# Graph attention and a mixture of experts on one core: the last tile but one is finished inside the last tile's first layer

## The chip, the cores and the metric

The kernel runs on one core of a Trainium2 chip. The metric is the device time of one execution in microseconds (us); lower is better. Before the change it is 952.95 us, the median of 3 runs (951.86 to 954.28).

## The reference: what is computed

The input `x` is 16 graphs of 512 nodes with 256 features, with one 512 x 512 mask `adj`. Two blocks follow, each with a residual:

```python
x = x + gnn(layernorm(x), W, a, beta, adj)          # graph attention over each graph
x = x + ffn(layernorm(x), Wg, bg, W1, b1, W2, b2)   # mixture of 8 experts, 2 per token

# ffn, per token: the 2 experts with the largest logits, weighted by a softmax over the two
h = x @ W1[e] + b1[e]            # 256 -> 1024
a, g = split(h, 2)
act = silu(a) * g                # 512
y += weight[e] * (act @ W2[e] + b2[e])   # 512 -> 256
```

## The kernel before

The kernel is written by hand for each engine: every engine has its own instruction list, and semaphores tie them together. Nothing is reordered by a scheduler; what is written first is issued first on its engine.

**First stage (to about 375 us).** The 16 graphs go through the attention in a pipeline. For each token the gate picks two experts, and the normalised row is scattered to the region of each expert in `expert_rows`. The change doesn't touch this stage.

**Second stage.** The rows of each expert are worked off in tiles of T = 256 rows; there are NT = 71 tiles, numbered 0 to 70. Even tiles use buffer set s = 0, odd ones s = 1. A tile t goes through these steps:

- `hidden(t)` on TensorE (line 787): the first layer in FA = 4 blocks m, each of 12 matmuls of 256 columns, into bank 2 + m. Each block raises `ag_ps`. Block m has to wait until the same block of the tile before is used up (`act_done`).
- `tile(t)` on ScalarE and VectorE, for each block m: `sil` (ScalarE, line 992), `act` (VectorE, line 1345), `ah` (ScalarE, line 1004, in the function `high`), `al` (VectorE, line 1367, in the function `low`). `ah` and `al` are the high and the low half of the activation in 16 bits. On both engines the `high` or `low` of block m - 1 is written behind the step of block m. VectorE then works out the row weights (`row_weights`).
- `results(t)` on TensorE (line 800): the second layer, 24 matmuls of 256 columns, two row halves j = 0 and 1 of 12 each. It waits for all four `al` of its tile (`al_done`). Each half raises `y_ps`.
- `result(t)` on ScalarE (line 1013) and VectorE (lines 1375 and 1377): scale the half by the row weight, add the bias. Each half raises `y_sb`.
- `add(t)` on GpSimd (line 600): two indirect DMAs, one for each half, add the rows of `ys` to the output in HBM at the token's place. Line 600 issues the DMA; how long it is busy there is the issue, and the rows land later. The first of the two waits until both adds of the tile before have landed (`added`), since two tiles can add to the same token.

The order is staggered by one tile: TensorE does `hidden(t + 1)` before `results(t)`, and ScalarE and VectorE do all of `tile(t + 1)` before `result(t)`. SyncE loads the rows of tile t + 2 when `hidden(t)` is through; the last such load belongs to tile 70. At the end SyncE waits until every add has landed.

Of the kernel before, what the change touches and what calls it, by code (L numbers as in the profile page):

```python
# [45 lines left out]
def build_gat_moe(nc, x, adj, gW, ga, gbeta, Wg, bg, W1, b1, W2, b2, out):  # L46
# [5 lines left out]
    FA = DFF // P  # L52
# [4 lines left out]
    NT = 2 * TOK // T + E - 1  # L57
# [147 lines left out]
    with ExitStack() as ctx:  # L205
# [409 lines left out]
        def _(pe):  # L615
# [156 lines left out]
            pe.matmul(bank[2][:, 0:E], ones16[:, :], macc[:, :], start=True, stop=True).then_inc(cnt_ps, 1)  # L772


            def hidden(t, s, e):

                pe.wait_ge(xs_in[s], 16 * ((t - s) // 2 + 1) if isinstance(t, int) else t * 8 + (16 - 8 * s))
                for m in range(FA):
                    wait(pe, act_done, FA * t - FA + m + 1 if not isinstance(t, int) or t > 0 else 0)
                    for half in range(2):  # L780
                        o = bank[2 + m][:, half * T:(half + 1) * T]
                        f = (half * FA + m) * P
                        terms = [(w1h, 0, 0), (w1h, 0, 1), (w1l, 0, 0)]
                        n_ = 0
                        for w, _, h in terms:
                            for k in range(KC):
                                i_ = pe.matmul(o, w[:, e * KC + k, f:f + P], xsT[s][:, h * KC + k, :],  # L787
                                               start=(n_ == 0), stop=(n_ == 3 * KC - 1))
                                n_ += 1
                    i_.then_inc(ag_ps, 1)  # L790
# [14 lines left out]
            def expert(t):  # L805
                return pe.value_load(tabe[0:1, bass.ds(t, 1)], min_val=0, max_val=E - 1)
# [14 lines left out]
            t = NT - 3  # L821
            hidden(t + 1, 1, expert(t + 1))
            results(t, 0, expert(t))
            hidden(t + 2, 0, expert(t + 2))
            results(t + 1, 1, expert(t + 1))
            results(t + 2, 0, expert(t + 2))


        @block.scalar
        def _(sc):  # L830
# [152 lines left out]
            sc.wait_ge(table, 3)  # L983
            sc.wait_ge(b1t_sb, 2)

            def tile(t, s):
                e = sc.value_load(tabe[0:1, bass.ds(t, 1)], min_val=0, max_val=E - 1)
                for m in range(FA):
                    sc.wait_ge(ag_ps, FA * t + m + 1)
                    wait(sc, act_done, FA * t + m - 1)  # L990
                    sc.nop(nofuse=True)
                    act_(sil[m % 2][:, :], bank[2 + m][:, 0:T], ACT.Silu, bias=b1T[:, bass.ds(e * MT + m, 1)],  # L992
                         scale=1.0 / (SX * SW)).then_inc(sil_done, 1)
                    if m >= 1:
                        high(t, s, m - 1)
                high(t, s, FA - 1)
# [25 lines left out]
            with sc.Fori(2, (NT - 1) // 2) as j:  # L1022
# [1 line left out]
                result(2 * j - 1, 1)  # L1024
                tile(2 * j + 1, 1)
                result(2 * j, 0)
            tile(NT - 1, 0)
            result(NT - 2, 1)
            result(NT - 1, 0)


# [1 line left out]
        def _(ve):  # L1033
# [301 lines left out]
            ve.wait_ge(b2_in, 16)  # L1335


            def tile(t, s):
                e = ve.value_load(tabe[0:1, bass.ds(t, 1)], min_val=0, max_val=E - 1)
                for m in range(FA):  # L1340
                    ve.wait_ge(sil_done, FA * t + m + 1)

                    wait(ve, ah_done, FA * t + m - 1)
                    wait(ve, al_done, FA * t + m - 1)
                    ve.scalar_tensor_tensor(act[m % 2][:, :], bank[2 + m][:, T:2 * T], b1S[:, bass.ds(e * MT + FA + m, 1)],  # L1345
                                            sil[m % 2][:, :], ALU.add, ALU.mult).then_inc(act_done, 1)
                    if m >= 1:
                        low(t, s, m - 1)
                low(t, s, FA - 1)
                row_weights(t, s)  # L1350
# [35 lines left out]
            with ve.Fori(2, (NT - 1) // 2) as j:  # L1386
# [1 line left out]
                result(2 * j - 1, 1)  # L1388
                tile(2 * j + 1, 1)
                result(2 * j, 0)  # L1390
            tile(NT - 1, 0)
            result(NT - 2, 1)
            result(NT - 1, 0)


# [22 lines left out]
```

## Time and profile before

| what | us |
|---|---|
| median of 3 runs | 952.95 |
| the profiled execution's own time | 952.55 |
| its span, first to last instruction | 950.8 |
| first stage, to the first matmul of tile 0 | about 377 |
| first matmul of tile 70 | 926.86 |
| last matmul | 937.23 |
| last add issued | 945.58 |

The profile is one execution. All times of its rows count from the start of its span. The name in front of a duration is the engine: PE is TensorE, ACT ScalarE, DVE VectorE, POOL GpSimd. A matmul row's end is modelled, so several matmuls of 0.27 us overlap, and their starts tell the pace. In brackets stands the idle time of the engine just ahead of the instruction and what ended it.

### The profile page before, as it was taken

To read this page: it belongs to the slowest core of one execution; us is meant where nothing else is said; L and a number is where in the kernel's file an instruction comes from. 1 tells how busy PE (TensorE), PEld (TensorE's weight loads), DVE (VectorE), ACT (ScalarE), POOL (GpSimd) and SP (SyncE) were. 2 spreads that over 40 slices of the span, in tenths; PEclk is the share of its full clock that TensorE was granted. 3 is DMA by queue.
4 is the path that set the end of the run, shared out by engine and by line. 5 is a ranking of instruction groups with operands and counts; after the bars stand their busy time and mean duration, and the time that the engine had idled before them with its cause. 6 is when DMAs were issued, how large, how long until landed. Compare 5 with 4: busy or idle time off the path is not lost. (4 is left out here: it accounts for less than half of the span.)

```text
span 950.8 us, 28434 instructions
## 1 busy us (share of the span) xinstructions
PE 853.4 (90%) x6798; PEld 752.8 (79%) x6799; DVE 673.5 (71%) x2358; ACT 556.8 (59%) x1179; POOL 440.2 (46%) x373
## 2 busy tenths in 40 slices
PE   3588799999999851999999999999999999999994
PEld 3466688888888741888888888888888888888883
DVE  4799989988899943666666666666666666666663
ACT  3788788778778640555555555555555555555552
POOL 4112677667666774133434343434333333333334
PEclk8799999999999965999999999999999999999998
DMA  8932544334433325244444444444444445454552
GB/s 292 325 115 100 190 169 155 122 111 172 156 117 117 140 102 179 47 68 67 67 67 67 66 68 66 69 67 68 67 67 67 67 66 68 66 71 65 71 65 34
DMA packets 137967, 98.03 MB, mean 103 GB/s; under 512 B 101136, under 2 KB 123984, under 8 KB 137808
## 3 DMA queue, kind: packets, MB, share of 16 engines
q1 hardware_dynamic: 110928, 61.75, 24.7%
q0 software_dynamic: 26592, 35.67, 21.4%
q8 instruction: 12, 0.20, 0.1%
q10 hardware_dynamic: 416, 0.26, 0.1%
q14 instruction: 19, 0.16, 0.1%
HBM read 32.33 MB, written 46.70 MB: 83 GB/s over the span
## 5 line engine op out<-in xcount | busy, mean ns | idle before, releaser
L600 POOL DMA_INDIRECT out_dram<-ys,tok x142 | 221.2, 1558 | 355.2 <-DVE ys L1377 320.1
L787 PE MATMUL bank<-xsT,w1h 128*128 128x256 f16 x2272 | 342.7, 274 | 16.7 <-DMA xsT<-expert_rows 16.7
L992 ACT ACTIVATE sil<-bank,b1T 128x256 f32<-128x256 f32 x284 | 134.5, 473 | 216.0 <-PE bank L787 182.9
L787 PEld LDWEIGHTS bank<-xsT,w1h 128*128 x2272 | 223.0, 98 | 43.3 <-issue 16.8
L1345 DVE SCALAR_TENSOR_TENSOR act<-bank,b1S,sil 128x256 f32<-128x256 f32 x284 | 137.3, 484 | 147.7 <-ACT sil L992 135.1
L787 PE MATMUL bank<-xsT,w1l 128*128 128x256 f16 x1136 | 217.8, 274 | 0.0
L585 POOL DMA_INDIRECT expert_rows<-xn,slot x128 | 144.8, 1131 | 47.8 <-issue 39.9
L800 PE MATMUL bank<-w2h,ah 128*128 x568 | 154.8, 273 | 0.0
L800 PE MATMUL bank<-w2l,ah 128*128 x568 | 154.8, 273 | 0.0
L800 PE MATMUL bank<-w2h,al 128*128 x568 | 154.8, 273 | 0.0
L709 PE MATMUL bank<-hs,pT 128*128 128x257 f32 x512 | 129.5, 398 | 10.6 <-DVE zb L1210 10.5
L1004 ACT ACTIVATE ah<-act 128x256 f16<-128x256 f32 x284 | 116.8, 411 | 28.1 <-DVE act L1345 26.8
L1367 DVE SCALAR_TENSOR_TENSOR al<-act,ah 128x256 f16<-128x256 f32 x284 | 118.8, 418 | 11.0 <-ACT ah L1004 6.4
L787 PEld LDWEIGHTS bank<-xsT,w1l 128*128 x1136 | 111.6, 98 | 13.3
L709 PEld LDWEIGHTS bank<-hs,pT 128*128 128x128 f32 x512 | 96.2, 195 | 27.0 <-issue 11.7
L1013 ACT ACTIVATE ys<-bank,wout 128x256 f32<-128x256 f32 x142 | 66.1, 465 | 40.6 <-PE bank L800 40.6
L677 PE MATMUL bank<-wxc,xT 128*128 128x258 f32 x256 | 66.7, 406 | 18.6 <-ACT xT L899 9.7
L677 PEld LDWEIGHTS bank<-wxc,xT 128*128 128x128 f32 x256 | 49.8, 201 | 30.2 <-ACT xT L899 11.3
L1377 DVE SCALAR_TENSOR_TENSOR ys<-b2b,wrow,ys 128x256 f32<-128x256 f32 x142 | 62.6, 482 | 10.1 <-issue 6.8
L959 ACT ACTIVATE at_s<-bank,hs 128x512 f32<-128x512 f32 x64 | 44.0, 693 | 30.6 <-DVE rmax L1198 27.6
L800 PEld LDWEIGHTS bank<-w2h,ah 128*128 128x128 f16 x568 | 55.6, 98 | 6.4
L800 PEld LDWEIGHTS bank<-w2h,al 128*128 128x128 f16 x568 | 55.6, 98 | 6.4
(135 smaller groups left out, 1067.8 us busy)
## 6 DMA issues: line engine op xcount, KB each, us to landing
xt<-in_x_dram SPq DMA_DIRECT2D x16, 512.0 KB, 5.3
xr<-in_x_dram SPq DMA_DIRECT2D x16, 512.0 KB, 3.6
out_dram<-xr SPq DMA_DIRECT2D x16, 512.0 KB
w1h<-in_L_ffn_W_dram SPq DMA_DIRECT2D x7, 512.0 KB, 7.9
w1l<-in_L_ffn_W_dram SPq DMA_DIRECT2D x7, 512.0 KB, 4.2
expert_rows<-pad SPq DMA_DIRECT2D x9, 260.0 KB, 2.8
out_dram<-ys,tok POOLq DMA_INDIRECT x142, 3.8
expert_rows<-xn,slot POOLq DMA_INDIRECT x128
```

The lines of the kernel that those rows point to most:

```text
L585: pool.indirect_dma_start(out=rows_d, out_offset=bass.IndirectOffsetOnAxis(ap=slot[s][:, k * NI + n:k * NI + n + 1], axis=0), in_=xn2[s][: ...
L600: pool.indirect_dma_start(out=acc_d, out_offset=bass.IndirectOffsetOnAxis(ap=tok[s][:, j:j + 1], axis=0), in_=ys[s][:, j, :], in_offset=No ...
L677: i_ = pe.matmul(bank[3 + n % 2][:, 0:C + 2], xT[:, k, n * P:(n + 1) * P], wxc[:, k, :], start=(k == 0), stop=(k == KC - 1))
L709: i_ = pe.matmul(bank[7][:, 0:C + 1], pT[i % 2][:, j, :], hs[s][:, j, 2:C + 3], start=(j == 0), stop=(j == NI - 1))
L787: i_ = pe.matmul(o, w[:, e * KC + k, f:f + P], xsT[s][:, h * KC + k, :], start=(n_ == 0), stop=(n_ == 3 * KC - 1))
L800: i_ = pe.matmul(bank[y_bank(s, j)][:, 0:C], a[s][:, k, j * P:(j + 1) * P], w[:, e * KF + k, :], start=(n_ == 0), stop=(n_ == 3 * KF - 1))
L992: act_(sil[m % 2][:, :], bank[2 + m][:, 0:T], ACT.Silu, bias=b1T[:, bass.ds(e * MT + m, 1)], scale=1.0 / (SX * SW)).then_inc(sil_done, 1)
L1004: act_(ah[s][:, m, :], act[m % 2][:, :], ACT.Copy, scale=SA / (SX * SW)).then_inc(ah_done, 1)
L1013: act_(ys[s][:, j, :], bank[y_bank(s, j)][:, 0:C], ACT.Identity, scale=wout[s][:, j:j + 1]).then_inc(yb_done, 1)
L1345: ve.scalar_tensor_tensor(act[m % 2][:, :], bank[2 + m][:, T:2 * T], b1S[:, bass.ds(e * MT + FA + m, 1)], sil[m % 2][:, :], ALU.add, ALU.m ...
L1367: ve.scalar_tensor_tensor(al[s][:, m, :], act[m % 2][:, :], SA / (SX * SW), ah[s][:, m, :], ALU.mult, ALU.subtract).then_inc(al_done, 1)
L1377: ve.scalar_tensor_tensor(ys[s][:, j, :], b2b[:, bass.ds(e, 1), :][:, 0, :], wrow[s][:, j:j + 1], ys[s][:, j, :], ALU.mult, ALU.add).then_ ...
```

## The change

In the last tile alone (tile 70), the result of tile 69 is taken from its place behind the whole tile and put between the first two and the last two blocks of the first layer, on TensorE, ScalarE and VectorE. The diff adds an argument for it to `hidden` and to the two functions `tile`:

```diff
--- before.py
+++ after.py
@@ -772,10 +772,11 @@
             pe.matmul(bank[2][:, 0:E], ones16[:, :], macc[:, :], start=True, stop=True).then_inc(cnt_ps, 1)
 
 
-            def hidden(t, s, e):
-
-                pe.wait_ge(xs_in[s], 16 * ((t - s) // 2 + 1) if isinstance(t, int) else t * 8 + (16 - 8 * s))
-                for m in range(FA):
+            def hidden(t, s, e, blocks=range(FA)):
+
+                if 0 in blocks:
+                    pe.wait_ge(xs_in[s], 16 * ((t - s) // 2 + 1) if isinstance(t, int) else t * 8 + (16 - 8 * s))
+                for m in blocks:
                     wait(pe, act_done, FA * t - FA + m + 1 if not isinstance(t, int) or t > 0 else 0)
                     for half in range(2):
                         o = bank[2 + m][:, half * T:(half + 1) * T]
@@ -821,8 +822,9 @@
             t = NT - 3
             hidden(t + 1, 1, expert(t + 1))
             results(t, 0, expert(t))
-            hidden(t + 2, 0, expert(t + 2))
+            hidden(t + 2, 0, expert(t + 2), range(FA // 2))
             results(t + 1, 1, expert(t + 1))
+            hidden(t + 2, 0, expert(t + 2), range(FA // 2, FA))
             results(t + 2, 0, expert(t + 2))
 
 
@@ -983,9 +985,11 @@
             sc.wait_ge(table, 3)
             sc.wait_ge(b1t_sb, 2)
 
-            def tile(t, s):
+            def tile(t, s, between=False):
                 e = sc.value_load(tabe[0:1, bass.ds(t, 1)], min_val=0, max_val=E - 1)
                 for m in range(FA):
+                    if between and m == FA // 2:
+                        result(t - 1, 1 - s)
                     sc.wait_ge(ag_ps, FA * t + m + 1)
                     wait(sc, act_done, FA * t + m - 1)
                     sc.nop(nofuse=True)
@@ -1024,8 +1028,7 @@
                 result(2 * j - 1, 1)
                 tile(2 * j + 1, 1)
                 result(2 * j, 0)
-            tile(NT - 1, 0)
-            result(NT - 2, 1)
+            tile(NT - 1, 0, between=True)
             result(NT - 1, 0)
 
 
@@ -1335,9 +1338,11 @@
             ve.wait_ge(b2_in, 16)
 
 
-            def tile(t, s):
+            def tile(t, s, between=False):
                 e = ve.value_load(tabe[0:1, bass.ds(t, 1)], min_val=0, max_val=E - 1)
                 for m in range(FA):
+                    if between and m == FA // 2:
+                        result(t - 1, 1 - s)
                     ve.wait_ge(sil_done, FA * t + m + 1)
 
                     wait(ve, ah_done, FA * t + m - 1)
@@ -1388,8 +1393,7 @@
                 result(2 * j - 1, 1)
                 tile(2 * j + 1, 1)
                 result(2 * j, 0)
-            tile(NT - 1, 0)
-            result(NT - 2, 1)
+            tile(NT - 1, 0, between=True)
             result(NT - 1, 0)
 
 
```

The expert number of tile 70 is now read by TensorE once more from the table `tabe` (a `TENSOR_LOAD` and the instructions behind it). No arithmetic is added or left out, and the loops over tiles 2 to 69 stay as they are. Line numbers grow: 787 becomes 788, 800 becomes 801, 992 becomes 996, 1004 becomes 1008, 1013 becomes 1017, 1345 becomes 1350, 1367 becomes 1372, 1377 becomes 1382; line 600 stays.

TensorE, in the middle of `hidden(70)`: `xsT_140` are the rows of tile 70, `w1h` and `w1l` the weights of the first layer, `ah_147` and `al_149` the activations of tile 69. Before:

```order
L787 MATMUL bank<-xsT_140,w1l 128x256
L787 ISA [waits act_done]
L787 MATMUL bank<-xsT_140,w1h 128x256
L787 ISA
L787 MATMUL bank<-xsT_140,w1h 128x256 x3
```

Now:

```order
L788 MATMUL bank<-xsT_140,w1l 128x256
L807 TENSOR_LOAD tabe
L807 ISA x2
L801 ISA [waits yb_done,al_done]
L801 MATMUL bank<-w2h,ah_147 128x256
```

Behind block m = 1 the second layer of tile 69 begins, where block m = 2 of tile 70 stood.

TensorE, where the second layer of tile 70 begins (`ah_146`, `al_148` are its activations). Before:

```order
L800 MATMUL bank<-w2h,ah_147 128x256
L800 MATMUL bank<-w2l,ah_147 128x256
L800 MATMUL bank<-w2h,al_149 128x256
L806 TENSOR_LOAD tabe
L806 ISA x2
L800 ISA [waits yb_done,al_done]
L800 MATMUL bank<-w2h,ah_146 128x256
```

Now:

```order
L788 MATMUL bank<-xsT_140,w1l 128x256
L788 REGISTER_ALU
L788 MATMUL bank<-xsT_140,w1l 128x256
L807 TENSOR_LOAD tabe
L807 ISA x2
L801 ISA [waits yb_done,al_done]
L801 MATMUL bank<-w2h,ah_146 128x256
```

What stands ahead of the wait for `al_done` was the second layer of tile 69, and is now the last block of the first layer of tile 70 itself.

ScalarE, in tile 70, from the `high` of block 0 on (`ys_151` is the result of tile 69, `ys_150` that of tile 70). Before:

```order
L1004 ACTIVATE ah_146<-act_144 128x256 [waits y_ps,act_done]
L992 ISA [waits ag_ps,act_done]
L992 ACTIVATE sil_142<-bank,b1T 128x256
L1004 ACTIVATE ah_146<-act_145 128x256 [waits act_done]
L992 ISA [waits ag_ps,act_done]
L992 ACTIVATE sil_143<-bank,b1T 128x256
L1004 ACTIVATE ah_146<-act_144 128x256 [waits act_done]
L1004 ACTIVATE ah_146<-act_145 128x256 [waits act_done]
L1013 ACTIVATE ys_151<-bank,wout_162 128x256 [waits y_ps,wout_done,added1]
L1013 ACTIVATE ys_151<-bank,wout_162 128x256 [waits y_ps]
L1013 ACTIVATE ys_150<-bank,wout_161 128x256 [waits y_ps,wout_done,added0]
L1013 ACTIVATE ys_150<-bank,wout_161 128x256 [waits y_ps]
```

Now:

```order
L1008 ACTIVATE ah_146<-act_144 128x256 [waits y_ps,act_done]
L1017 ACTIVATE ys_151<-bank,wout_162 128x256 [waits y_ps,wout_done,added1]
L1017 ACTIVATE ys_151<-bank,wout_162 128x256 [waits y_ps]
L996 ISA [waits ag_ps,act_done]
L996 ACTIVATE sil_142<-bank,b1T 128x256
L1008 ACTIVATE ah_146<-act_145 128x256 [waits act_done]
L996 ISA [waits ag_ps,act_done]
L996 ACTIVATE sil_143<-bank,b1T 128x256
L1008 ACTIVATE ah_146<-act_144 128x256 [waits act_done]
L1008 ACTIVATE ah_146<-act_145 128x256 [waits act_done]
L1017 ACTIVATE ys_150<-bank,wout_161 128x256 [waits y_ps,wout_done,added0]
L1017 ACTIVATE ys_150<-bank,wout_161 128x256 [waits y_ps]
```

The two rows of `ys_151` moved ahead of the last two blocks of tile 70. VectorE's list moves in the same way.

## Rows read from the trace of the kernel before

**Rows 1.** The page: busy time of each engine (share of the span) xinstructions

```profile
PE 853.4 (90%) x6798; PEld 752.8 (79%) x6799; DVE 673.5 (71%) x2358; ACT 556.8 (59%) x1179; POOL 440.2 (46%) x373
```

**Rows 2.** Chain of waits that ended last, from 900 us: start, us, what

```profile
940.75 2.77 issue
...
945.27 1.86 POOLq L205
```

**Rows 3.** Timeline of GpSimd: start, us, instruction, in brackets idle before

```profile
929.45 1.55 POOL L600 DMA_INDIRECT out_dram<-ys,tok  x1 [4.16 <-DVE ys L1377]
931.30 1.55 POOL L600 DMA_INDIRECT out_dram<-ys,tok  x1 [0.30 <-issue]
937.12 1.77 POOL L600 DMA_INDIRECT out_dram<-ys,tok  x1 [4.26 <-DVE ys L1377]
939.19 1.55 POOL L600 DMA_INDIRECT out_dram<-ys,tok  x1 [0.30 <-issue]
943.72 1.55 POOL L600 DMA_INDIRECT out_dram<-ys,tok  x1 [2.98 <-issue]
945.58 1.55 POOL L600 DMA_INDIRECT out_dram<-ys,tok  x1 [0.31 <-issue]
```

**Rows 4.** Line 600, 931 to 932.8 us: the issue, and its start to landing

```profile
L600 POOL DMA_INDIRECT out_dram<-ys,tok x1: 1555/1555/1555, 931.3 to 931.3; - x1
...
DMA to landing us min/median/max: 3.6/3.6/3.6
```

**Rows 5.** The same for the issue at 939.19 (939.1 to 940.7 us)

```profile
DMA to landing us min/median/max: 3.8/3.8/3.8
```

**Rows 6.** Timeline of TensorE, tiles 70, 69 and 70 again

```profile
926.86 0.60 PE L787 MATMUL bank<-xsT,w1h 128*128 128x256 f16 x4
...
931.88 0.38 PE L787 MATMUL bank<-xsT,w1l 128*128 128x256 f16 x2
932.10 0.27 PE L800 MATMUL bank<-w2h,ah 128*128 x1
...
934.72 0.27 PE L800 MATMUL bank<-w2h,ah 128*128 x1
...
937.23 0.27 PE L800 MATMUL bank<-w2h,al 128*128 x1
```

**Rows 7.** Timeline of ScalarE, from the last block of tile 70

```profile
932.46 0.47 ACT L992 ACTIVATE sil<-bank,b1T 128x256 f32<-128x256 f32 x1 [0.53 <-PE bank L787]
...
933.59 0.42 ACT L1004 ACTIVATE ah<-act 128x256 f16<-128x256 f32 x1 [0.36 <-DVE act L1345]
...
936.36 0.47 ACT L1013 ACTIVATE ys<-bank,wout 128x256 f32<-128x256 f32 x1 [0.91 <-PE bank L800]
937.60 0.47 ACT L1013 ACTIVATE ys<-bank,wout 128x256 f32<-128x256 f32 x1 [0.76 <-PE bank L800]
```

**Rows 8.** Timeline of VectorE, tile 69's last block, tile 70's, and the results

```profile
926.18 0.42 DVE L1367 SCALAR_TENSOR_TENSOR al<-act,ah 128x256 f16<-128x256 f32 x1 [0.15 <-ACT ah L1004]
...
934.04 0.43 DVE L1367 SCALAR_TENSOR_TENSOR al<-act,ah 128x256 f16<-128x256 f32 x1 [0.15 <-ACT ah L1004]
...
935.78 0.88 DVE L1377 SCALAR_TENSOR_TENSOR ys<-b2b,wrow,ys 128x256 f32<-128x256 f32 x2
...
936.98 0.48 DVE L1377 SCALAR_TENSOR_TENSOR ys<-b2b,wrow,ys 128x256 f32<-128x256 f32 x1 [0.24 <-ACT ys L1013]
938.10 0.48 DVE L1377 SCALAR_TENSOR_TENSOR ys<-b2b,wrow,ys 128x256 f32<-128x256 f32 x1 [0.64 <-ACT ys L1013]
```

**Rows 9.** Stretches: A:B, us, busy by engine, then TensorE's clock, DMA share, GB/s

```profile
90.29:92.29 2.00, 0.01 (x2) 0.01 (x1) 1.93 (x12) 2.00 (x5) 1.80 (x2) 1.00 0.00 0
...
338.36:340.36 2.00, 0.00 (x1) 0.00 (x0) 2.00 (x2) 1.95 (x3) 1.70 (x2) 1.00 0.19 67
340.36:341.50 1.14, 1.14 (x8) 1.14 (x8) 1.11 (x4) 0.00 (x0) 0.83 (x2) 0.73 0.33 117
```

**Rows 10.** A stretch of the loop, columns as in Rows 9

```profile
894.90:902.70 7.80, 7.80 (x74) 7.00 (x72) 4.93 (x18) 4.03 (x11) 3.11 (x2) 1.00 0.53 72
```

## The prediction

> **What bounds the kernel now.** I read the page first, then the chain of waits at the end of the span, then the timelines of the four engines from 921 us on. The page has TensorE busy for 90% of the span [rows 1]. In the loop it is busy without a gap: all of 7.80 us at a clock of 1.00 [rows 10]. So each tile costs what TensorE takes for it, and the change takes nothing from that: it moves work inside the last tile, and no matmul goes. What it can change is only what comes after TensorE's last dense stretch. The reader should look there for the engine that ends last.
>
> It is not TensorE. Its last matmul starts at 937.23 [rows 6], the span ends at 950.8. Between them the chain of waits has GpSimd alone, and a wait of 2.77 us that it books as issue [rows 2]. GpSimd's timeline tells what that is. The adds of tile 68 start at 929.45 and 931.30, those of tile 69 at 937.12 and 939.19, those of tile 70 at 943.72 and 945.58 [rows 3]. Tile 69's first add waited 4.26 us for VectorE's `ys`, but tile 70's first add did not: its `ys` was done at 936.98 + 0.48 = 937.46 [rows 8], 6.3 us earlier. It waited until tile 69's second add had landed, 3.8 us after its issue at 939.19, thus at 943.0 [rows 5], and started 0.72 us behind that. So the end of the kernel is: `ys` of tile 69, then two rounds of two adds each. The sooner tile 69 reaches GpSimd, the sooner all ends, until something else comes last.
>
> From tile 70's first add to the end of the span it is 950.8 - 943.72 = 7.08 us: 1.86 to the second add, then 5.22 until that has landed and the program closes.
>
> **What the change removes.** On TensorE, block m of the first layer takes (932.10 - 926.86) / 4 = 1.31 us, and a tile's second layer 934.72 - 932.10 = 2.62 us, 1.31 for each half [rows 6]. Tile 69's second layer starts two blocks earlier, at 926.86 + 2.62 = 929.48 in place of 932.10. Its activations don't hold it: the last `al` of tile 69 ended at 926.18 + 0.42 = 926.60 [rows 8]. Its first half ends 0.16 us behind the next start, at 929.48 + 1.31 + 0.16 = 930.95, the second at 932.26 (the 0.16 is 931.88 + 0.38 against the next start 932.10 [rows 6]).
>
> ScalarE takes a half about 0.1 us behind its modelled end (937.60 against 937.23 + 0.27 [rows 6, 7]), VectorE starts 0.62 us behind ScalarE (936.98 against 936.36 [rows 7, 8]) and takes 0.48. So tile 69's first half is in `ys` at 930.95 + 0.1 + 0.62 + 0.48 = 932.15. GpSimd starts an add 0.86 us behind the end of `ys`: before, the first of the two `ys` in the row of 935.78 ended at 936.26, and the add started at 937.12 [rows 3, 8]. That gives 933.0, against 937.12: 4.1 us earlier.
>
> **Where the stall goes.** Most of these 4.1 us can't be used, since now tile 68 is late. Its adds stay where they are, 929.45 and 931.30, for nothing before them moves. The second has landed 3.6 us after its issue, at 934.90 [rows 4]. GpSimd's start behind a landing was 0.72 us. So tile 69's first add starts at 935.62. The other bound takes the whole handover of the end as it was, 943.72 - 939.19 = 4.53 us from second add to next first add: 931.30 + 4.53 = 935.83. I take 935.62, since both parts of it have rows of their own. The gain at this point is 937.12 - 935.62 = 1.50 us.
>
> The second add of tile 69 follows after 1.85 us, as in tile 68, and not after the 2.07 us that tile 69 took before (its first add was busy for 1.77 instead of 1.55 [rows 3]). I take 1.85, as five of the six rows have 1.55, and keep 2.07 as the other bound. So: 937.47. Then the handover of 4.53: tile 70's first add at 942.00, its second at 943.86, the end of the span at 942.00 + 7.08 = 949.08. **The sum is 950.8 - 949.08 = 1.7 us of gain**; with both other bounds it is 1.72 - 0.21 - 0.22 = 1.3 us.
>
> **What it adds: tile 70 comes late to its second layer.** Before, TensorE had tile 69's second layer to do while the last block went through ScalarE and VectorE. This cover is gone. Block m = 3 now ends at 934.72 + 0.16 in place of 932.26, so everything behind it moves by 2.62 us: `sil` from 932.46 to 935.08, `ah` from 933.59 to 936.21, `al` from 934.04 to 936.66, its end from 934.47 to 937.09 [rows 7, 8]. The other queues don't add to that: both engines keep their order, and `ys` of tile 69, now ahead of block 2 on both, is off ScalarE at 932.36 + 0.47 = 932.83, before block 2 is ready there (932.10 + 1.31 + 0.16 + 0.2 = 933.77). So TensorE idles from 934.72 to 937.09, 2.4 us, and a wake-up on top. That wake-up has no row, since TensorE never waits for `al` in the loop. Nearest is ScalarE's start 0.20 us behind a matmul's end (932.46 against 932.26 [rows 6, 7]). I take 0.20; nothing and 0.86, GpSimd's, are the bounds. Tile 70's second layer starts at 937.29, 2.57 us later than before.
>
> That makes `ys` of tile 70 end at 937.46 + 2.57 = 940.03 and 938.58 + 2.57 = 941.15 [rows 8], and with 0.86 GpSimd may start at 940.89 and 942.01. It needs them at 942.00 and 943.86. So the 2.57 us cost nothing, but the cover is thin: 1.1 us for the first half, 1.85 for the second. Beyond that each us of delay costs one. With a wake-up of 0.86 still 0.4 us are left.
>
> The row weights of tile 70 move behind its late `al` too. Before, VectorE needed 935.78 - 934.47 = 1.31 us from there to the first `ys`, tile 69's [rows 8]. Now that is 937.09 + 1.31 = 938.40, before the 939.55 at which ScalarE's half lets VectorE begin. The extra read of the expert number on TensorE lies ahead of work that is queued or waits anyway, and costs nothing; without that cover it would come off the 1.1 us.
>
> At the handover the Trainium skill would have it otherwise. "DMA: Bandwidth & Descriptors", section "Anatomy of one DMA — SWDGE (gpsimd) path", gives about 2.0 us and the bytes over 436 GB/s for such a DMA, with about 0.1 us for the semaphore. For 128 KB that is an estimate of 2.3 us; behind the 1.55 us of the issue row it makes 3.85 us, and the row to landing has 3.8, so the trace agrees as far as the landing. By it the next add would start there, and the row says 0.72 us later; the sum by the page would be 2.8 us of gain, by the row 1.7.
>
> **The rivals.**
>
> *The clock falls while TensorE waits.* TensorE stands idle for about 2.5 us just ahead of its last 24 matmuls. Before, idle stretches of like length went both ways: 2.00 us to 92.29 and the clock stayed at 1.00; 2.00 us to 340.36, and in the 1.14 us behind it the clock was 0.73 [rows 9]. At half clock (1.2 in place of 2.4 GHz) the pace of 0.11 us per matmul doubles, and each half takes 1.31 us more. The first half would be ready for GpSimd at 942.20, 0.2 late; the second at 942.01 + 2.62 = 944.63, where it is needed at 943.86 + 0.2. The second add then starts 0.77 us later, and the gain is about 0.95 us: 952.0. Ahead of the idle stretch that kept its clock TensorE was busy, and it is so here; this speaks for the forecast.
>
> The Trainium skill has this rule in "TensorE: Matmul & The Clock Gate", Part 1: the clock is gated to half when the engine has been idle. By that rule this rival is what happens; the trace has both outcomes.
>
> *GpSimd starts right at a landing.* Tile 69's add would start at 934.90, its second at 936.75, and that would land at 940.55; tile 70 isn't there before 940.89, so the gain is 943.72 - 940.89 = 2.8 us: 950.1. Against it stands the one handover by landing that the stretch has, with its 0.72 us.
>
> *Tile 70's late result takes the place of the wait.* If it is over 1.1 us later than I have it, it sets the end. Places for that: a second layer that starts with an empty queue on TensorE and must be issued with its register instructions; VectorE busy with the row weights. Each of them alone, at up to 1 us over the cover, gives 952.0 to 952.9. At 1.1 + 1.7 = 2.8 us the change does nothing; a TensorE that isn't slowed in its matmuls has no row of that size.
>
> *Slower.* TensorE's program is longer by a table read behind its loop. If its loop came to lie so that each of the 33 passes paid for fetching instructions, each 0.1 us would cost 3.3 us. From 0.05 us per pass the gain is gone; at 0.14 the kernel is slower by over 0.3%. For it speaks only that TensorE has no slack in the loop; against it that the loops hold the same instructions, and that TensorE shows no gap there [rows 10]. At 0.14 us: 955.8.
>
> **How the numbers follow.** The profiled execution took 952.55 us, 0.40 under the median of 952.95. The sum gives 950.85 against its own time, and the same gain off the median 951.25; I give 951.2. Chances: the forecast, 1.3 to 1.7 us of gain, 0.62; the clock 0.14; the late result 0.12; GpSimd right at the landing 0.06; slower 0.04; the rest, 0.02, is spread. The likeliest case's own range is 951.2 to 951.7. The whole range has to take in 950.1 at the one end and the case without any gain at the other, 953.0. What a measurement of this kernel can tell from no change is about 0.3%, 2.9 us. The forecast, the clock and the late result are all within it. Faster by more needs the case of 2.8 us with a little on top, or runs that scatter that way: 0.08. Slower: 0.04 for the loop, 0.01 for scatter.
>
> **What would show it.** In the profile of the changed kernel: tile 69's second layer (line 801) from about 929.5, without a gap ahead of it; its `ys` on VectorE ending near 932.1; tile 69's first add near 935.6, released by a landing and not by `ys`; idle TensorE from 934.9 to 937.3 and a clock of 1.00 behind it; tile 70's first add near 942.0, still by a landing; the span's end near 949.1. I am wrong if tile 70's first add is released by VectorE, if tile 69's add starts before 935 or after 936, if the handover is not about 4.5 us, or if the loop's tiles no longer take what they took.

## The result, and the profile after

The changed kernel takes 950.76 us (median of 17 runs, 948.91 to 952.88), the kernel before 952.74 us in as many runs beside it. The ratio is 0.9978, with a 95% interval of 0.9970 to 0.9985: about 2.0 us faster (1.4 to 2.9 by the interval), against 1.7 forecast, and inside the 0.3% that the prediction took for what can be told from no change. The time itself lies 0.4 us below the 951.2 to 951.7 of the likeliest case and well within the whole range, 950.1 to 953.0.

The profiled execution took 949.11 us with a span of 947.3. That is 3.5 us less than the span before, but only half of it belongs to the change. Tile 70's first matmul starts at 925.11, against 926.86 [rows 6], and TensorE's program up to it is the same. Executions differ by this much ahead of the last tile: over three of the profiles with the loop unchanged the stretch from tile 0's first matmul to tile 70's is 548.9, 550.0 and 550.5 us. So from here on times of the last tile are counted from **its own first matmul (call it t)**. Before, the span ends at t = 950.8 - 926.86 = 23.94; now at 947.3 - 925.11 = 22.19. The change is worth 1.75 us there. Tile 69's first add starts 1.44 us earlier. The other 0.31 us come behind it, 0.22 of them because that add is busy for 1.55 us now and was for 1.77 before [rows 3]. The base of 23.94 is one execution's.

GpSimd's timeline now (start, us, instruction, idle before it and what ended that), which answers to [rows 3]:

```profile
927.70 1.55 POOL L600 DMA_INDIRECT out_dram<-ys,tok  x1 [4.16 <-DVE ys L1382]
929.55 1.55 POOL L600 DMA_INDIRECT out_dram<-ys,tok  x1 [0.30 <-issue]
933.93 1.55 POOL L600 DMA_INDIRECT out_dram<-ys,tok  x1 [2.82 <-DMA out_dram<-ys,tok]
935.78 1.55 POOL L600 DMA_INDIRECT out_dram<-ys,tok  x1 [0.31 <-issue]
940.36 1.55 POOL L600 DMA_INDIRECT out_dram<-ys,tok  x1 [3.02 <-DMA out_dram<-ys,tok]
942.22 1.55 POOL L600 DMA_INDIRECT out_dram<-ys,tok  x1 [0.31 <-issue]
```

Tile 69's first add (933.93, t = 8.82; before t = 10.26) is no longer released by VectorE's `ys` but by a landing, tile 68's. From there on it is the forecast chain: 1.85 us to the second add, 4.58 to tile 70's first, 1.86 to its second, 5.08 to the end. The chain of waits now shows the two landings by name (start, us, what), where before it had an anonymous wait [rows 2]:

```profile
929.55 3.62 DMA out_dram<-ys,tok
...
935.78 3.83 DMA out_dram<-ys,tok
939.65 0.71 issue
```

The landing takes 3.6 and 3.8 us from the issue, as before [rows 4, 5], and GpSimd starts again 0.7 us behind it.

TensorE, the new order, answering to [rows 6]: first layer up to block 1, tile 69's second layer, the rest of the first layer, then tile 70's second layer behind a gap.

```profile
925.11 0.60 PE L788 MATMUL bank<-xsT,w1h 128*128 128x256 f16 x4
...
927.73 0.27 PE L801 MATMUL bank<-w2h,ah 128*128 x1
...
932.75 0.38 PE L788 MATMUL bank<-xsT,w1l 128*128 128x256 f16 x2
935.51 0.39 PE L801 MATMUL bank<-w2h,ah 128*128 x1 [2.38 <-DVE al L1372]
935.70 0.42 PE L801 MATMUL bank<-w2l,ah 128*128 x1
...
938.47 0.42 PE L801 MATMUL bank<-w2h,al 128*128 x1
938.69 0.32 PE L801 MATMUL bank<-w2h,ah 128*128 x1
938.84 0.27 PE L801 MATMUL bank<-w2l,ah 128*128 x1
```

The gap is the forecast one. The matmuls behind it are not: they start 0.21 us apart until 938.69, then 0.11. The stretches show why (A:B, us, busy by engine, then TensorE's clock, DMA share, GB/s):

```profile
933.20:934.00 0.80, 0.00 (x0) 0.00 (x0) 0.30 (x2) 0.66 (x2) 0.07 (x1) 1.00 0.00 0
935.00:936.00 1.00, 0.48 (x3) 0.43 (x4) 0.93 (x7) 0.00 (x0) 0.69 (x2) 0.68 0.00 0
936.00:937.00 1.00, 1.00 (x7) 0.69 (x6) 0.27 (x3) 0.00 (x0) 1.00 (x1) 0.50 1.03 128
938.00:939.00 1.00, 1.00 (x8) 0.74 (x6) 0.00 (x0) 0.47 (x1) 0.00 (x0) 0.62 0.86 107
939.00:940.00 1.00, 0.88 (x9) 0.54 (x6) 0.49 (x1) 0.03 (x1) 0.00 (x0) 1.00 0.09 13
```

The clock was at 1.00 while TensorE had work and in the gap up to 935.00. It had fallen to 0.50, that is 1.2 in place of 2.4 GHz, by the time the second layer began at 935.51, and was back at 1.00 after 15 matmuls. ScalarE and VectorE follow, answering to [rows 7, 8]:

```profile
938.43 0.47 ACT L1017 ACTIVATE ys<-bank,wout 128x256 f32<-128x256 f32 x1 [3.53 <-PE bank L801]
```

```profile
930.01 0.48 DVE L1382 SCALAR_TENSOR_TENSOR ys<-b2b,wrow,ys 128x256 f32<-128x256 f32 x1 [0.25 <-ACT ys L1017]
...
934.93 0.42 DVE L1372 SCALAR_TENSOR_TENSOR al<-act,ah 128x256 f16<-128x256 f32 x1 [0.15 <-ACT ah L1008]
...
939.06 0.49 DVE L1382 SCALAR_TENSOR_TENSOR ys<-b2b,wrow,ys 128x256 f32<-128x256 f32 x1 [2.25 <-ACT ys L1017]
940.48 0.48 DVE L1382 SCALAR_TENSOR_TENSOR ys<-b2b,wrow,ys 128x256 f32<-128x256 f32 x1 [0.94 <-ACT ys L1017]
```

Tile 69's first `ys` is done at 930.49. The last `al` ends at 935.35, t = 10.24, where 937.09 - 926.86 = 10.23 was forecast. The first `ys` of tile 70 ends at 939.55, t = 14.44, where 940.03 - 926.86 = 13.17 was forecast: 1.27 us later. With GpSimd's 0.8 us behind a `ys` that is t = 15.25, and by the landing tile 70's first add starts at t = 15.25 too. The forecast cover of 1.1 us is used up to nothing in this execution, and tile 70's first add is still where the landing lets it start.

### The profile page after: what moved, and what is told of

It reads as the page before. It is cut to its first block, busy times and chain, and to the rows that moved or that the text cites. A ratio compares the mean times of both kernels' runs of the same rounds, so it can differ in the third digit from the quotient of the medians.

```text
span 947.3 us, 28437 instructions
## 1 busy us (share of the span) xinstructions
PE 853.3 (90%) x6798; PEld 752.8 (79%) x6799; DVE 673.5 (71%) x2358; ACT 557.1 (59%) x1179; POOL 439.3 (46%) x373
## 4 chain that ended last, share of the span: by engine, by line
PE 69%; DVE 11%; issue 8%; POOL 4%; ACT 3%; DMA 3%; SPq 1%; DVEq 0%; POOLq 0%; ACTq 0%
PE bank L788 39%; PE bank L801 19%; PE bank L709 5%; PE bank L677 5%; POOL expert_rows L585 3%; DVE at_s L1189 2%; DVE em L1201 2%; DVE st L1171 2%; ACT xn2f L941 1%; DMA w2h<-in_L_ffn_W_dram 1%; DVE xr L1163 1%; DMA out_dram<-ys,tok 1%; DVE st L1042 1%; DVE rinv L1210 1%; PE bank L662 1%
## 5 line engine op out<-in xcount | busy, mean ns | idle before, releaser
L801 PEld LDWEIGHTS bank<-w2l,ah 128*128 128x128 f16 x568 | 55.8, 98 | 6.7
```

The source lines that it names most:

```text
L801: i_ = pe.matmul(bank[y_bank(s, j)][:, 0:C], a[s][:, k, j * P:(j + 1) * P], w[:, e * KF + k, :], start=(n_ == 0), stop=(n_ == 3 * KF - 1))
```

## The experiments

My theory: three rounds of adds, of tiles 68, 69 and 70, each held by the landing of the one before, set the end; tile 70's own result has a cover that the clock can use up. The rivals: TensorE's last stretch sets the end; or the second layer is slow for another reason than its clock. All runs are compared with the kernel before in the same session, of which the medians were 952.7 to 953.7.

| kernel | us, median | ratio to before, 95% interval | 69's first add | 70's first `ys` ends | 70's first add | end |
|---|---|---|---|---|---|---|
| before | 952.74 | | 10.26 | 10.60 | 16.86 | 23.94 |
| changed | 950.76 | 0.9978 (0.9970 to 0.9985) | 8.82 | 14.44 | 15.25 | 22.19 |
| changed, again | 951.41 | 0.9980 (0.9971 to 0.9989) | 8.91 | 13.17 | 15.26 | 22.30 |
| TensorE's part alone | 955.46 | 1.002 (1.001 to 1.003) | 12.88 | 14.40 | 19.33 | 26.41 |
| ScalarE's and VectorE's part alone | 952.95 | 0.9996 (0.9987 to 1.0006) | 8.89 | 15.61 | 16.40 | 23.47 |
| tile 70 adds elsewhere | 951.19 | 0.9978 (0.9968 to 0.9987) | 8.89 | 13.35 | 14.11 | 21.77 |
| the same, TensorE kept busy | 950.50 | 0.9969 (0.9957 to 0.9982) | 8.95 | 13.18 | 13.93 | 21.43 |
| changed, TensorE kept busy | 952.08 | 0.9984 (0.9969 to 0.9999) | 8.96 | 13.18 | 15.37 | 22.44 |
| changed, block by block | 951.17 | 0.9985 (0.9972 to 0.9997) | 9.07 | 12.21 | 15.30 | 22.36 |
| results 68 and 69 moved, block by block | 949.94 | 0.9968 (0.9955 to 0.9982) | 7.61 | 12.29 | 13.93 | 21.11 |
| the same, again | 950.01 | 0.9968 (0.9955 to 0.9981) | 7.55 | 12.30 | 13.92 | 20.93 |
| results 67 to 69 moved, block by block | 949.57 | 0.9969 (0.9956 to 0.9982) | 7.38 | 12.21 | 13.79 | 20.81 |
| each result moved, behind two blocks | 970.72 | 1.0182 (1.0158 to 1.0207) | 7.14 | 12.20 | 13.42 | 20.59 |
| each result moved, behind three blocks | 961.59 | 1.0077 (1.0058 to 1.0097) | 7.89 | 12.21 | 14.32 | 21.48 |

The four columns on the right are t, in us, from one profile each; t = 0 is tile 70's first matmul (where it shows only within a merged row, the first matmul of tile 69's second layer less the 2.62 us of two blocks, or the 3.93 of three). Four profiles with the changed kernel's chain of landings (changed, again, TensorE kept busy, block by block) end between 22.19 and 22.44, so a difference of 0.2 us in this column says nothing.

**TensorE's part alone.** ScalarE and VectorE keep the old order:

```diff
-            tile(NT - 1, 0, between=True)
+            tile(NT - 1, 0)
+            result(NT - 2, 1)
             result(NT - 1, 0)
```

> Only TensorE gets the new order; ScalarE and VectorE keep tile 69's result behind all of tile 70. Times are counted from the first matmul of tile 70, since the stages ahead vary by over 1 us from one execution to the next: before, the span ends at 23.94, in the changed kernel at 22.19. My theory (tile 69's arrival at GpSimd, then two rounds of adds): tile 70's al ends at 10.24 as in the changed kernel, VectorE's first ys of tile 69 comes 1.31 us behind it, ends at 12.0, the first add starts at 12.9, tile 70's at 19.3 to 19.5, the end is at 26.3 to 26.5: 2.4 to 2.6 us later than before, 955.2 us. Rival (the end hangs on when TensorE is through with tile 70, and the place of tile 69's result on the other engines is indifferent): 22.2, as in the changed kernel.

The end is at 26.41, tile 69's first add at 12.88, both as the theory has them. GpSimd's rows:

```profile
939.17 1.55 POOL L600 DMA_INDIRECT out_dram<-ys,tok  x1 [6.88 <-DVE ys L1383]
941.03 1.55 POOL L600 DMA_INDIRECT out_dram<-ys,tok  x1 [0.30 <-DVE ys L1383]
945.62 1.55 POOL L600 DMA_INDIRECT out_dram<-ys,tok  x1 [3.04 <-issue]
```

TensorE did here just what it does in the changed kernel, the gap (2.37 us) and the half clock behind it included, and the kernel is slower than before. So TensorE's own order is not what the gain comes from; when tile 69 reaches GpSimd is.

**ScalarE's and VectorE's part alone.** TensorE keeps the old order:

```diff
-            hidden(t + 2, 0, expert(t + 2), range(FA // 2))
-            results(t + 1, 1, expert(t + 1))
-            hidden(t + 2, 0, expert(t + 2), range(FA // 2, FA))
+            hidden(t + 2, 0, expert(t + 2))
+            results(t + 1, 1, expert(t + 1))
```

> Only ScalarE and VectorE get the new order; TensorE does all four blocks of tile 70 and then tile 69's second layer, as before. Counted from the first matmul of tile 70. Both engines now wait for tile 69's second layer (8.0) before they go on with block 2 of tile 70, so its al ends at about 11.2 and TensorE idles for 3.5 us. Theory (tile 69's first add is held by the landing of tile 68 at 8.8, and tile 70's by whichever is later, the landing at 15.25 or its own ys): ys of tile 70 at 15.4, first add at 16.3, end at 23.2: 0.7 us earlier than before, 1.0 later than the changed kernel; about 951.8 us. Rival (only landings count, the last tile's result has cover enough): 22.2.

Tile 69's first add is at 8.89, as early as with the full change. The profile puts it down to the landing; its own `ys` came at the same moment (935.73 + 0.86 = 936.59, against a start at 936.62). But both engines hold back blocks 2 and 3 of tile 70 behind a result that TensorE delivers late, and TensorE then waits long for the last `al`:

```profile
939.45 0.28 PE L801 MATMUL bank<-w2h,ah 128*128 x1 [3.69 <-DVE al L1371]
939.57 0.36 PE L801 MATMUL bank<-w2l,ah 128*128 x1
939.72 0.42 PE L801 MATMUL bank<-w2h,al 128*128 x1
939.93 0.42 PE L801 MATMUL bank<-w2h,ah 128*128 x1
```

Tile 70's first add starts at 16.40 by its own `ys` (forecast 16.3), and the end is 0.47 us earlier than before (forecast 0.7). The time can't tell it from no change. Here the last tile's own result does set the end: what the rival of a late result describes exists, 1.1 us beyond the landing (938.58 + 3.7 + 0.72 = 943.00, against 944.13).

Most of that is the clock again, which fell at the second matmul. The twelfth matmul, the last of the first half, starts at 941.63; at the full pace of 0.11 us it would start at about 940.65. Then, as an estimate, tile 70's first add starts 0.98 us earlier, at t = 15.4, 0.15 behind the landing, and the end is near 22.5. By this estimate the part of ScalarE and VectorE alone has most of the gain in an execution that keeps its clock, and TensorE's part guards it against one that doesn't. No run with this order and TensorE kept busy was made, so this isn't shown.

**Tile 70 adds elsewhere.** Its adds go to another buffer in HBM and wait for no landing; the output leaves out its rows:

```diff
+    side_d = nc.dram_tensor("side", (TOK + T, C), F32, kind="Internal").ap()
...
-            add(NT - 1, 0, NT // 2)
+            add(NT - 1, 0, 0, acc=side_d)
```

> The changed kernel, but tile 70 adds into another HBM buffer (so its rows are left out of the output) and its first add no longer waits for the landing of tile 69. Counted from the first matmul of tile 70. If in the changed kernel the last tile's own result is as late as the landing (its ys ended at 14.44, and GpSimd started at 15.25; TensorE ran at half clock), nothing moves: first add at 15.2 to 15.3, end at 22.2. If the landing alone held it, with the 1.1 us of cover that I forecast: first add at 14.1, end at 21.1.

The first add starts at 14.11, 1.1 us ahead of where the landing lets it start in the changed kernel: the cover that I had forecast as 1.1. The end, forecast at 21.1, is at 21.77. This says nothing yet about the changed kernel's own profile, because the clock fell at another moment here. TensorE did ten matmuls of the second layer at full pace, then slowed:

```profile
938.62 0.27 PE L802 MATMUL bank<-w2h,ah 128*128 x1
938.73 0.35 PE L802 MATMUL bank<-w2l,ah 128*128 x1
938.88 0.42 PE L802 MATMUL bank<-w2h,al 128*128 x1
939.09 0.42 PE L802 MATMUL bank<-w2h,ah 128*128 x1
```

The first half came in time and the second late, and the second add waits for it (t = 16.47, 0.81 us idle and released by `ys`):

```profile
943.70 1.55 POOL L601 DMA_INDIRECT side<-ys,tok  x1 [0.81 <-DVE ys L1383]
```

**The same, with TensorE kept busy.** Twenty matmuls that nobody uses fill the gap (`yb_done`, which they wait for, counts halves of results read out of their bank; tile 69's are long read by then):

```diff
+            pe.wait_ge(yb_done, JT * (t + 2))
+            for i in range(20):
+                pe.matmul(bank[7][:, T:2 * T], w1h[:, 0, 0:P], xsT[0][:, 0, :], start=True, stop=True)
             results(t + 2, 0, expert(t + 2))
```

> As the one before (tile 70 adds into another buffer and waits for no landing, its rows are left out of the output), and TensorE does 20 further matmuls of 256 columns, whose result nobody uses, while it waits for the last al. Counted from the first matmul of tile 70. Theory (the idle stretch lets the clock fall, and this costs tile 70's first half 1.2 us): the clock stays at 1.00, ys of tile 70 ends at 13.2, the first add starts at 14.0, the end is at 21.0, 1.2 us earlier than the changed kernel. Rival (the second layer is slow behind a wait for another reason, such as its issue from an empty queue): the matmuls take 0.21 us each though the clock is at 1.00, and the end stays at 22.2.

The second layer's matmuls go 0.11 us apart from the first on, behind the same wait for the same `al`:

```profile
936.48 0.28 PE L802 MATMUL bank<-w2h,ah 128*128 x1 [0.20 <-DVE al L1376]
```

In the changed kernel's second execution, below, the pace is the same with nothing in the gap. Their pace behind a wait is therefore a matter of the clock alone, and the rival of a slow issue falls. The first `ys` ends at 13.18 and the first add starts at 13.93, as forecast. The end, at 21.43, is 0.4 us later than I had said: the second add came 2.10 instead of 1.85 us behind the first, and its landing and the close took 5.4 instead of 5.1.

**The changed kernel, with TensorE kept busy.** The same twenty matmuls in the same place, the adds as in the changed kernel.

> The changed kernel with 20 further matmuls of 256 columns on TensorE while it waits for the last al; their result is not used. Nothing else differs, tile 70's first add waits for the landing of tile 69. Counted from the first matmul of tile 70. The clock stays at 1.00 and ys of tile 70 ends at 13.2 instead of 14.4. Theory (the landing sets the end, with 1.1 us of cover over it at full clock and none at half clock): first add of tile 70 at 15.2, end at 22.1, as in the changed kernel within 0.2; 950.8 us. Rival (the half clock costs the changed kernel what it costs TensorE): end at 20.9 to 21.0.

`ys` of tile 70 ends 1.26 us earlier than in the changed kernel's first profile, and its first add doesn't move: 15.37, released by the landing. The end is at 22.44.

```profile
943.33 1.55 POOL L600 DMA_INDIRECT out_dram<-ys,tok  x1 [3.00 <-DMA out_dram<-ys,tok]
```

So in the changed kernel the half clock costs nothing at the end. The median of 952.08 lies above the changed kernel's, with an interval from 0.9969 to 0.9999 that holds its 0.9978.

**Block by block.** The second layer of tile 70 waits for one `al` at a time, within the first row half:

```diff
+                        if early and j == 0:
+                            pe.wait_ge(al_done, FA * t + k + 1)
                         for a, w in ((ah, w2h), (ah, w2l), (al, w2h)):
```

> The changed kernel, but the second layer of tile 70 starts as soon as al of block 0 is there and waits for one more block at a time, instead of for all four first. Counted from the first matmul of tile 70. TensorE's one idle stretch of 2.4 us turns into three, the longest about 1 us; its first half ends near 10.9 instead of 13.2, ys ends near 12.1. Theory (landings set the end): first add of tile 70 at 15.2, end 22.1, the same as the changed kernel. Rival (TensorE's stall or its clock sets it): end at 20.9 or earlier.

The gap of 2.4 us becomes three short ones (the longest 0.80 us idle), the clock stays at 1.00 through the second layer, `ys` ends at 12.21, and the end, 22.36, doesn't move. This and the run before say the same: speeding up tile 70's own result doesn't help while the landings come last.

**Two results moved.** Result 68 goes between the halves of tile 69 as well, on all three engines (the lines show TensorE's part), and tile 70's second layer starts block by block:

```diff
-            hidden(t + 1, 1, expert(t + 1))
+            hidden(t + 1, 1, expert(t + 1), range(FA // 2))
             results(t, 0, expert(t))
+            hidden(t + 1, 1, expert(t + 1), range(FA // 2, FA))
```

> As the one before, and the result of tile 68 too is put between the halves of tile 69's first layer, on all three engines. Counted from the first matmul of tile 70. Theory (a chain of landings from tile 67 on): tile 68's first add is released by the landing of tile 67, at 1.3 instead of 2.6; tile 69's at 7.6 instead of 8.8; tile 70's at 14.0 instead of 15.2, its ys being there since 12.1; end at 20.9: 1.3 us off the changed kernel, 3.0 off the kernel before, about 949.7 us. Rival (tile 69's al is late for its second layer, which TensorE reaches 2.62 us into tile 70 while al ends at 2.4): a gap there, and what is won is lost.

> Results of tiles 68 and 69 between the halves of the next tile's first layer, second layer of tile 70 started block by block: once more, in more rounds, to see whether it is faster than the changed kernel. From the chain of landings 1.1 us less than the changed kernel (end at 21.1, counted from the first matmul of tile 70), 2.8 less than before: ratio to before 0.9970, to the changed kernel 0.999, which these rounds may not tell apart from 1.

Moving the head of the chain moves the end. GpSimd's rows: tile 68's first add is now held by tile 67's landing, at t = 1.04. Before it started at 2.59, by its own `ys`.

```profile
927.53 1.55 POOL L600 DMA_INDIRECT out_dram<-ys,tok  x1 [3.04 <-DMA out_dram<-ys,tok]
...
934.10 1.55 POOL L600 DMA_INDIRECT out_dram<-ys,tok  x1 [3.16 <-DVE ys L1389]
```

Behind the second row the profile names `ys`. But the first `ys` had ended at 932.98, 1.12 us earlier, and tile 68's landing (929.38 + 4.0 us) with GpSimd's 0.72 behind it makes 934.10, so here it was the landing. In the repeat the landing would allow 934.7, `ys` ended at 934.27, and the add started 0.85 behind that, at 935.12: there `ys` came last. With two results moved tile 69's add stands where the one takes over from the other.

The end is at 21.11 and, again, 20.93, 1.1 to 1.4 us off the changed kernel. The medians follow (949.94 and 950.01), but the intervals against before, 0.9955 to 0.9981 and 0.9971 to 0.9989 for the changed kernel in the same session, overlap. Side by side in that session, seven of its eight runs are at or below 950.28, and eleven of the changed kernel's twelve at or above 950.57. So the times point the way that the profiles' last 24 us show, though the two intervals alone don't part them.

**Three results moved.** Result 67 goes between the halves of tile 68 in the same way.

> As the one before, with the result of tile 67 too between the halves of tile 68's first layer. Counted from the first matmul of tile 70. Theory: the landing of tile 68 no longer holds tile 69 (it would let it start at 6.0), its own ys does, at 6.5 to 7.3, because VectorE and ScalarE run late behind the second split; tile 70's first add at 13.1 to 13.7, end at 20.2 to 20.8; ahead of that each further split may cost TensorE 0.1 to 0.5 us, as in the loop, where it was 0.26 per tile. Net 0 to 0.6 us off the one before. Rival (each tile moved forward takes 1.3 us off): end at 19.8 and no gap on TensorE.

The end is at 20.81, 0.1 to 0.3 us ahead of the kernel before it, which one profile can't tell from scatter; tile 69's first add, tile 70's and the end each lie just behind the ranges that I gave. Tile 69's first add at 7.38 is released by VectorE's `ys`, 4.1 us idle before it: the landings have stopped counting there. Moving further tiles has little left to win; with every result moved, the next kernel, the end is at 20.59.

**The changed kernel again.**

> The changed kernel once more, for a second profile and for its time beside the next two. Counted from the first matmul of tile 70: tile 69's first add at 8.8 to 9.1, tile 70's at 15.2 to 15.4, end at 22.1 to 22.4. My theory is that the clock falls at some moment of or behind the idle stretch that differs between executions, so that ys of tile 70 ends anywhere from 13.2 to 14.5, and the end doesn't follow it. Rival: the clock falls at the same place each time, and ys ends at 14.4 again. 950.8 us.

The same program with the same gap, and the clock never fell in its second layer; it is at 1.00 in both stretches:

```profile
938.00 0.28 PE L801 MATMUL bank<-w2h,ah 128*128 x1 [2.38 <-DVE al L1372]
```

```profile
937.90:938.90 1.00, 0.90 (x9) 0.81 (x10) 0.67 (x6) 0.00 (x0) 0.69 (x2) 1.00 0.48 19
938.90:939.90 1.00, 1.00 (x12) 0.90 (x10) 0.39 (x1) 0.24 (x1) 1.00 (x1) 1.00 0.80 111
```

`ys` ends at 13.17, the forecast number, and the end is at 22.30. `ys` is 1.27 us earlier than in the first execution and the end 0.11 later, so the end doesn't follow it.

**Each result moved, in the loop too.** First behind two blocks, then behind three (`FA - 1` in place of `FA // 2`), in both with tile 70's second layer block by block:

```diff
+            def split(t, s):
+                hidden(t + 1, 1 - s, expert(t + 1), range(FA // 2))
+                results(t, s, expert(t))
+                hidden(t + 1, 1 - s, expert(t + 1), range(FA // 2, FA))
```

> As the one before, with the result of each tile between the halves of the next tile's first layer, from tile 3 on, so in the loop as well. Counted from the first matmul of tile 70. Theory: in the loop nothing but the adds' times move (7.86 us per tile is more than the 6.4 of a round of adds), so tile 68's adds are no longer held by a landing; tile 69's first add starts at 6.2 by its ys, tile 70's at 12.9 by its ys or by the landing at 12.6; end at 19.9, 2.3 us off the changed kernel, about 948.6 us. Rival (al is there only 0.2 us before TensorE needs it, and each tile loses a little): each 0.1 us per tile costs 6.8 us in all; slower than the kernel before from 0.06 us on.

> The result of each tile from 2 on stands behind the first three blocks of the next tile's first layer instead of behind two, in the loop as well; the second layer of tile 70 starts block by block. Every list of instructions has as many table reads and waits per tile as in the kernel that lost 17.7 us with the place behind two blocks. Rival A (there the al came too late: it ends 2.4 us into the next tile, where TensorE asks for it at 2.6): here it asks at 3.9, nothing is lost in the loop, two tiles take 15.72 us, and the adds give what they can: tile 69's first add at 7.5 counted from the first matmul of tile 70, tile 70's at 13.9 by the landing, end at 20.8 to 21.1; 949.9 us. Rival B (the extra table reads, waits and register instructions in the middle of a tile cost TensorE): again about 0.26 us per tile, 970 us. My bet is A, though the late kernel's rows show al ending 0.7 us ahead of the matmul that waited for it, which speaks for B or for a slow wake-up.

At the end both gain (20.59 and 21.48), though each less than its forecast, and both lose far more in the loop. From tile 0's first matmul to tile 70's it is 570.6 and 560.8 us, against 548.9 to 550.5: about 0.3 and 0.16 us per tile. The first forecast, 948.6 us, missed by 22 us, and its rival happened. With two blocks the gap is ahead of the second layer, in one of every two tiles:

```profile
894.85 0.28 PE L804 MATMUL bank<-w2h,ah 128*128 x1 [0.32 <-issue]
```

Between 500 and 900 us TensorE idles there 25 times, 10.3 us in all; with three blocks it is twice, 0.4 us, though its second layer still starts mostly 0.1 to 0.35 us late in such places. The bet, that with three blocks nothing is lost, failed; and so did the rival that it is all the same. Half of the loss goes with the place, half stays. What the remaining half is, the runs don't settle. The rows name no engine for the gap, only issue, and the `al` had ended 0.7 us before that matmul (893.15 + 0.99 = 894.14). The extra table reads and waits per tile are a candidate that no run took by itself.

## Why the prediction was right, and where it was not

- **The place of the end.** GpSimd's two rounds of adds behind tile 69's `ys`: right. TensorE's part alone made the end 2.5 us later, and tile 69's add had come 2.6 us later.
- **What the gain runs into.** Tile 68's landing, and the first add of tile 69 at 935.62 - 926.86 = 8.76: measured 8.82 and 8.91. Without that landing the add would have been 2.6 us earlier, by its `ys` (930.49 + 0.86 = 931.35 against 933.93). This is where most of what TensorE's order frees stays, and the kernel with two results moved ends another 1.1 to 1.4 us earlier.
- **The handover.** 4.53 us forecast from one row; measured 4.38 and 4.58. All that were held by a landing in these profiles lie between 4.37 and 4.73. The second add at 1.85: right in both executions; the 2.07 us of before didn't come back in them, but there are 1.96 in the kernel with ScalarE's and VectorE's part alone and 2.10 in another. The forecast had 0.2 us of its gain from this. Together: end at t = 22.22 forecast, 22.19 and 22.30 measured.
- **A start right at the landing.** By the fixed cost that the Trainium skill gives ("DMA: Bandwidth & Descriptors", section "Anatomy of one DMA — SWDGE (gpsimd) path") and the issue row the landing was estimated at 3.85 us; here it was 3.6 and 3.8. GpSimd started 0.7 us behind it each time, so the rival of a gain of 2.8 us didn't happen.
- **Tile 70's late second layer.** The last `al` at 10.23, measured 10.24; TensorE's first matmul behind it forecast at 10.43, measured 10.40. The wake-up, of which no row was at hand, is 0.16 us from `al`'s end, against the 0.20 taken.
- **The step that missed: the clock.** I forecast 1.00 behind the gap, and gave a fall 0.14. Four profiles have the same gap of 2.4 us: in the changed kernel's first and in the kernel with TensorE's part alone the clock was at half from the second layer's first matmul on, in the kernel with the other buffer it fell ten matmuls into it, and only in the changed kernel's second it stayed. So the case that I gave 0.14 came in three of four. My reason, that TensorE had been busy ahead of the gap, doesn't decide: it was busy ahead of all four. The page "TensorE: Matmul & The Clock Gate" (Part 1) of the Trainium skill has the clock gated to half when the engine has been idle; the prediction took this to mean that any idle stretch ends in a fall. That was reading it too widely: the trace agrees in three of the four, and in one the clock stayed at 1.00.
- **Why the time came out right all the same.** The price that I set for a fall, 0.77 us, was too high: it took all 24 matmuls at half pace, and the clock came back after 15, so the second half was ready at t = 15.85 + 0.86 = 16.71, and needed at 17.11. The first half was 1.27 us late, and its cover, 15.25 - 13.17 - 0.8 = 1.28 us by the two executions, was just as large. That the fall cost nothing here was luck: with a landing a little earlier, or a clock that came back later, the fall would have cost time, as it did with ScalarE's and VectorE's part alone.
- **A sum that doesn't hold.** For the late result the prediction gives 952.0 to 952.9 at up to 1 us over the cover. From 951.2 it is 952.2 at most; the forecast doesn't use it.

## What to carry to other kernels

Ask of a chain at the end not only what releases it first, but what holds it next: here 4.0 us of earlier arrival moved the next add by 1.44, because the landing of the tile before held it for the other 2.6. Moving work forward on one part of a pipeline alone made it slower (TensorE) or gave nothing that could be measured (ScalarE and VectorE, where a fallen clock took about 1 us of it). Where idle time is made on TensorE, ask what half its clock would cost behind it, and how much cover there is. An order that pays once, at the drain, may cost at each pass of a loop in which one engine has no slack.

## What the runs showed of the hardware

After the same idle stretch of TensorE of 2.38 us (2.37 in one), with the engine busy ahead of it, the granted clock was 0.50 from the start of the next work in two executions, fell ten matmuls into the work in a third, and was 1.00 throughout in a fourth, which ran the same program as one of the first two. After 3.69 us it fell at the second matmul. At 0.50 the 256-column matmuls start 0.21 us apart, at 1.00 0.11. Twenty matmuls in the gap kept it at 1.00 both times that this was tried, and so did waits of at most 1.15 us each in its place, in the six profiles that have them.

An indirect add from GpSimd of 128 rows of 256 numbers landed 3.6 to 4.5 us behind its start (the last 14 of the kernel before, 3.8 in the median), with 1.55 us of it for the issue; a dependent one followed no sooner than 4.37 us behind that start in any of these profiles.
